# Issue order of the probability-times-v products in two attention layers

**Trace summary.** How to read it: one execution, slowest core, us unless ns; L and a number is a source line. 1 busy time by engine, 2 the same in 40 slices (tenths; PEclk the granted TensorE clock), 3 DMA queues, 4 the chain that set the end, 5 groups by cost and what they waited for, 6 DMA issues and landing times.

```text
span 1057.9 us, 21615 instructions
## 1 busy us (share of the span) xinstructions
PE 882.5 (83%) x7074; PEld 575.2 (54%) x7074; DVE 586.3 (55%) x1695; ACT 474.2 (45%) x957; POOL 395.9 (37%) x583
## 2 busy tenths in 40 slices
PE   2468998999999952888725989999898999999996
PEld 1134555555555531877613556556565647777774
DVE  2445686877778837333336886667675652232231
ACT  1024565656565630333221545455455564444442
POOL 3111242333333331677632543334242253543341
PEclk8558697989898985899956798899999899999998
DMA  2656233232232202677572332323232200000000
GB/s 60 172 144 145 67 89 95 62 97 83 83 101 63 62 17 94 223 284 272 200 189 80 87 97 78 102 67 110 71 102 82 63 3 1 20 10 11 10 10 20
DMA packets 68523, 95.95 MB, mean 91 GB/s; under 512 B 8038, under 2 KB 55430, under 8 KB 63846
## 3 DMA queue, kind: packets, MB, share of 16 engines
q1 hardware_dynamic: 65958, 89.95, 27.6%
q0 software_dynamic: 2496, 5.12, 1.8%
HBM read 51.74 MB, written 19.33 MB: 67 GB/s over the span
## 4 chain that ended last, share of the span: by engine, by line
PE 47%; DMA 17%; issue 12%; POOL 8%; DVE 8%; SPq 6%; ACT 1%; POOLq 0%; DVEq 0%; ACTq 0%
DMA q_stack<-qk_dram 10%; PE banks L1580 7%; PE banks L1755 7%; PE banks L1746 7%; PE banks L1565 6%; PE banks L1547 6%; DMA qk_dram<-work 3%; SPq L633 3%; POOL routed_y L835 2%; DVE nmax L1155 2%; PE banks L1562 2%; SPq L636 2%; POOL work L761 2%; POOL work L828 2%; PE banks L1544 2%
## 5 line engine op out<-in xcount | busy, mean ns | idle before, releaser
L1155 DVE TENSOR_REDUCE nmax<-banks 128x2 f32<-128x512 f32 (+1 forms) x448 | 302.0, 686 | 194.1 <-PE banks L1547 192.1
L952 ACT ACTIVATE stage<-banks 128x512 f32<-128x512 f32 x448 | 260.3, 597 | 214.0 <-PE banks L1565 211.6
L1547 PE MATMUL banks<-k_stack,q_stack 72*128 72x256 bf16 (+1 forms) x1024 | 195.0, 288 | 43.4 <-DMA q_stack<-qk_dram 38.4
L1565 PE MATMUL banks<-q_stack,k_stack 75*128 75x256 bf16 (+1 forms) x1024 | 186.4, 278 | 0.0
L1580 PE MATMUL banks<-stage,v 128*32 128x256 f32 (+1 forms) x2048 | 162.3, 392 | 0.4 <-ACT work L959 0.3
L1547 PEld LDWEIGHTS banks<-k_stack,q_stack 72*128 72x128 bf16 x1024 | 98.9, 107 | 85.3 <-DMA q_stack<-qk_dram 31.6
L1565 PEld LDWEIGHTS banks<-q_stack,k_stack 75*128 75x128 bf16 x1024 | 90.0, 103 | 76.0 <-issue 30.2
L1755 PEld LDWEIGHTS banks<-late 128*128 128x128 f32 x768 | 98.9, 192 | 38.2 <-issue 38.2
L761 POOL TENSOR_TENSOR work<-work 128x512 bf16<-128x512 f32 x32 | 37.1, 1159 | 200.5 <-DVE work L1147 200.5
L1054 ACT ACTIVATE late<-banks,late 128x512 f32<-128x512 f32 x96 | 66.0, 687 | 82.8 <-PE banks L1746 82.8
L1755 PE MATMUL banks<-late 128*128 128x128 f32 x768 | 99.8, 275 | 0.0
(11 more groups left out here) (199 smaller groups left out, 1238.6 us busy)
## 6 DMA issues: line engine op xcount, KB each, us to landing
late<-late SPq DMA_DIRECT2D x39, 578.0 KB
k_stack<-qk_dram SPq DMA_DIRECT2D x96, 192.0 KB
q_stack<-qk_dram SPq DMA_DIRECT2D x96, 192.0 KB
qk_dram<-work SPq DMA_DIRECT2D x64, 192.0 KB, 2.3
late<-L_ffn_W SPq DMA_DIRECT2D x16, 256.0 KB, 7.3
late<-routed_y SPq DMA_DIRECT2D x8, 256.0 KB, 4.2
out<-x SPq DMA_DIRECT2D x7, 256.0 KB, 2.3
routed_x<-xn SPq DMA_DIRECT2D x4, 256.0 KB, 2.3
```

The lines of the kernel that those rows point to most:

```text
L952: act.activation(probs[:, m % RING, j:j + heads, q0:SEQ], ps_st[:, a.bank(b, u, T_BANKS), 0:heads * (SEQ - q0)].rearrange("p (h q) -> p h ...
L1155: dve.tensor_reduce(nmax[:, b.pair, qt, h:h + heads], ps_s[:, a.bank(b, u, S_BANKS), :].rearrange("p (h k) -> p h k", h=heads), AX.X, ALU.max,
L1547: last = pe.matmul(bank[:, h, :], q_stack[0:STACK, b.ring, h0 + h, qt * P:(qt + 1) * P], k_stack[0:STACK, b.ring, h0 + h, 0:keys], start=n ...
L1565: last = pe.matmul(bank[:, h, :], k_stack[0:SHIFT + PARTS, b.ring, h0 + h, kt * P:(kt + 1) * P], q_stack[0:SHIFT + PARTS, b.ring, h0 + h, ...
```

**Old kernel.**

| what | value |
|---|---|
| time, median of 3 (lowest, highest) | 1073.17 us (1060.02, 1084.97) |
| the profiled execution: its time, its span | 1059.81 us, 1057.9 us |
| TensorE matmul (PE) busy | 882.5 us, 83% |
| VectorE busy, ScalarE busy | 586.3 us (55%), 474.2 us (45%) |
| p_v matmuls, L1580: records, busy, mean of one | 2048, 162.3 us, 392 ns |
| row maxima, L1155 DVE: count, mean of one | 448, 686 ns |
| exp of a unit, L952 ACT: count, mean of one | 448, 597 ns |
| granted TensorE clock, mean of the span | 0.878 of full |

**Computes.**

```python
# layer 0 (x: 16 x 256 x 128); layer 1 is the same with a causal mask and without W_o
qkv = layernorm(x) @ W_qkv
scores = einsum('bhqd,bhkd->bhqk', q, k) * SCALE
attn = softmax(scores, axis=-1)
out = einsum('bhqk,bhkd->bhqd', attn, v)
x = x + layernorm(out @ W_o + b_o)
```

**Modification.** Both products of a quarter get the slot of the second. In the plain layer the slots of m = 0 to 7 go from 3, 5, 7, 9, 11, 13, 15, 17 to 5, 5, 9, 9, 13, 13, 17, 17; in the causal layer from 3, 4, 6, 7, 9, 10, 12, 13 to 4, 4, 7, 7, 10, 10, 13, 13. The wait of each product on the exp results is computed from its slot and moves along.

```diff
         lasts = [max(u for u, unit in enumerate(self.units_T) if unit[0] == m) for m in range(PVS)]
-        self.pv_slot = [u + 2 for u in lasts]
+        self.pv_slot = [lasts[m + 1 - m % 2] + 2 for m in range(PVS)]
```

**Predicted.** TensorE was taken to set the pace in the attention layers. Pairs save 27 us, less 5 to 8 us waiting for VectorE and 5 to 7 us lost to the stack DMA, leaving about 14 us: 1059 us, range 1043 to 1074.

**After the run.** The edit cost 1.9% of the run time.

The kernel became slower: 1079.27 us median (1075.69 to 1087.11) against 1066.6 us for the kernel before on the same chip, ratio 1.0189 with a 95% interval of 1.0109 to 1.0269. The profiled execution took 1078.35 us, its span is 1076.3 us.

What follows compares the result with a forecast made beforehand.

Steps and rivals of the forecast that it cites:

- About half of TensorE's saving is lost in the iterations that end on the stack DMA: Iterations bounded by the stack DMA: projection-to-stack chain covers two iterations, so about half the saving there is lost, 5 to 7 us.
- TensorE sets the pace, so a shorter stream of matmuls counts: Attention layers: TensorE has little idle time, so fewer switches between matmul shapes count, except in iterations ending on the stack DMA.
- A pair saves 0.21 us, 27 us in all: Causal layer's existing last pair takes 0.86 us, apart 0.64 and 0.43; 127 new pairs give 27 us at full clock.
- The lumps make TensorE wait 5 to 8 us more for VectorE: Plain layer: three slots without product follow each other, so matmuls wait for VectorE's maxima, 5 to 8 us beyond 4.9 us.
- The strongest way to the other side: Lumps starve VectorE and ScalarE in nearly every light stretch, DMA eats the causal gain: about 1083 us; slower by over 2%: 0.05.

**Why the prediction was wrong.**

The forecast was 1059 us (1043 to 1074), a gain of 14 us; the kernel took 1079 us beside 1066.6 us for the kernel before; the ratio is 1.0189, a loss of 1.9%. The main cause is the place of one product in four. The change moves the first product of each batch's second quarter behind the scores that wait for the q and k stacks (the split copies of q and k that DMAs bring) and ahead of the scores whose maximum VectorE must finish before it splits q and k for the next stacks. That lengthened the chain that closes once per iteration by 0.8 to 0.9 us (from the first scores behind the stack wait to the subtraction of the split: 3.60 to 4.48 us in the plain layer, 2.81 to 3.63 us in the causal one), and the waits of TensorE for the stacks grew from 64.6 to 87.2 us. With only this quarter paired the kernel took 1081.4 us against 1063.9 us before (ratio 1.0197); with this quarter apart and the other three paired it took 1049.6 us (0.9882); with all paired and this pair behind those scores 1054.4 us (0.9866).

- **About half of TensorE's saving is lost in the iterations that end on the stack DMA, 5 to 7 us.** This is the step that failed. The forecast took the chain from projection to stack for one that covers two iterations beside TensorE, and it had no term for a change that makes this chain longer. But the steps of the split stand behind maxima in VectorE's in-order stream, and these maxima need scores that are issued after the stack wait. So the loop closes in one iteration, and a product put between the wait and those scores lengthens it. TensorE's idle time in the steady parts grew by 12.6 and 9.7 us in place of a loss of 5 to 7 us. Moving this one product in the plain layer alone, with no pair formed, cost 1.3% (1078.1 us against 1065.2 us).
- **TensorE sets the pace, so a shorter stream of matmuls counts.** This holds in part: with the second quarter left apart, three quarters of the pairs gained 1.2%, about what the forecast expected of all of them. It didn't hold where the chain was made longer.
- **A pair saves 0.21 us, 27 us in all.** Nearly right: a pair measured 1.10 us where two separate products cost 1.34 us, and the busy time of these matmuls fell by 20.8 us, from 162.3 to 141.5 us. What makes up the 0.24 us was not isolated. The Trainium skill says, in TensorEngine Tiling (Array Packing), Key Properties, that changing the tiling mode drains TensorE. The trace agrees as far as it goes: a pair spares one change from full-width matmuls to products of 32 output columns and back, and 0.24 us was saved.
- **The lumps make TensorE wait 5 to 8 us more for VectorE.** It waited less than that: the wait of the scores for maxima went from 4.9 to 6.6 us, with 2.6 us of new waits for ScalarE. The loss with the one product moved and no pair formed shows that no burst is needed for it.
- **The strongest way to the other side.** I named starvation in the light slots, with 1083 us; its own terms (1073.2 us, 64 stalls of 0.4 us, 13.4 us gained in the plain layer) add up to 1085 us. The measured time is near either number by chance, as the loss had another reason.
- **The clock was left out of the sum.** The moved product is run just behind the stack wait, where the granted clock often falls from 2.4 to 1.2 GHz. Where the clock stayed full, the added time up to the subtraction was 0.3 to 0.4 us (means 3.18 to 3.47 us in the plain layer, 2.68 to 3.04 us in the causal one); where it was lower there, it was 0.7 and 1.3 us (means 4.34 to 5.06 us, 3.19 to 4.47 us). Such iterations also became more frequent: in 12 of the 23 steady ones the clock fell within 8 us behind the projection, against 7 before. By these means the place alone, at full clock, makes about 8 of the 20 us that the 23 iterations add in this stretch (an estimate); the rest came with the lower clock. How much of the loss the clock makes by itself was not isolated.

How a lower clock looks, from busy time by stretch in the kernel after: three causal iterations in a row, the middle one with a stack wait of 3.79 us. The columns are stretch, length, busy us of TensorE, its weight loads, VectorE, ScalarE and GpSimd, then the granted clock, DMA share and GB/s.

```profile
694.90:713.10 18.20, 15.53 (x174) 10.80 (x173) 12.11 (x33) 9.52 (x19) 6.56 (x12) 1.00 0.30 91
713.10:736.90 23.80, 20.01 (x175) 13.11 (x174) 12.11 (x33) 9.71 (x19) 6.55 (x12) 0.78 0.25 80
736.90:753.10 16.20, 15.42 (x175) 10.76 (x174) 11.91 (x33) 9.48 (x19) 6.57 (x12) 1.00 0.26 83
```

The same matmuls took 20.01 us instead of 15.4 to 15.5 us. The Trainium skill describes this in TensorE: Matmul & The Clock Gate, HAM oscillation: waits for a DMA between stretches of matmuls let the clock fall, so that the next stretch starts slow. The trace agrees in kind: with the wait of 3.79 us the clock fell, and this iteration had a mean clock of 0.78.

**What to carry to other kernels.**

When work is moved on an engine, ask not only what the move saves on it, but which instruction now starts later and who waits for that one in order: an in-order engine that serves two streams (here maxima and split) ties them together. A wait for a DMA is not a constant; follow it back to what issued it, and if that chain passes through the waiting engine itself, it can close once per iteration; where an iteration ends on it, only what shortens it makes the kernel faster. Here issuing two short steps earlier on VectorE was worth 3.8 to 4.0% against the kernel before, and pairing all the products was worth nothing beside it. When a chain has been shortened, look for the next one: a path through ScalarE and another DMA then ended last, and the pair of the second quarter stood in that one too (0.79 us of it, against 0.36 us for a product alone).

**What the runs showed of the hardware.**

The length of a wait alone didn't tell whether the clock fell. In the causal steady part with the change, waits of 2.01 and 2.49 us left the clock at full, while one of 1.75 us was followed by a lower one; with the split early, eleven waits of 0.9 to 2.3 us in this part left it at 1.00 throughout.
